# A second graph layer computed per tile in two parts, and a network's end split in two

### Which function is being tuned?

```python
edge_index = jnp.stack([src, dst])                      # 100000 edges, 3125 nodes of 128
h = jnp.maximum(_layernorm(x, axis=-1), 0.0)
x = x + _L0_gnn_ref(h, edge_index, ...)                 # two _priv_conv, widths 256 and 128
h = jnp.maximum(_layernorm(x, axis=-1), 0.0)
x = x + _L1_gnn_ref(h, edge_index, ...)                 # a graph U-net of nine gcn_conv
return x

def _priv_conv(h, src, dst, n, Wl, bl, Wr, scale):
    xn = _l2norm(h)
    agg = jax.ops.segment_sum(xn[src], dst, num_segments=n)
    h_norm = jnp.linalg.norm(h, axis=-1, keepdims=True)
    out = _l2norm(agg) * h_norm * scale
    out = out @ Wl + bl + h @ Wr
    return _l2norm(out)
```

### What does the change do?

The second layer of the fast branch gets functions of its own on three engines. TensorE projects the first eight tiles ahead of the row norms; the squares of both halves of the aggregate are taken per block on ScalarE and added on VectorE, so that the row norms need one product per tile. The l2 scale, residual, mean, centering, variance and scaling run per tile, with the sums as accumulators of the same instructions, in two parts of 12 and 13 tiles. The last convolution adds the bias after each pass; twelve tiles are transposed in the middle of the second pass, added and stored, and the other thirteen after it. The fast branch now stands in the If and the general one in the Else, on every engine; what the Else holds is unchanged and left out here.

```diff
+        agg_squares = region3[:, 0:PAD]
+        new_squares = region3[:, 5008:5008 + 3 * BLOCK].rearrange("p (r n) -> p r n", r=3)
+        own_rows = parts[:, 3200:6400].rearrange("p (t f) -> p t f", t=TILES)
...
         N_WEIGHTS = 15
+        OUT_EARLY = 3
+        OUT_TURN = 12
+        EARLY = 4
+        LN_PARTS = ((0, 12), (12, TILES))
...
+        def project_slot(g, k, n):
+            return psum[:, g % BLOCKS, 0:512].rearrange("p (k t f) -> p k t f", k=2, t=2)[:, k, 0:n, :]
...
+            def store_rows(early):
+                middle = 4 * OUT_EARLY * P
+                for c0, c1, groups in ((0, middle, early), (middle, whole, len(GROUPS4))):
+                    sp.wait_ge(final_ready, groups if groups else len(GROUPS4))
+                    sp.dma_start(out[c0:c1, :].rearrange("(t p) f -> p t f", p=P),
+                                 nodebuf[:, c0:c1].rearrange("p (t f) -> p t f", f=FEAT)).then_inc(stored, DMA)
+                sp.dma_start(out[whole:NODES, :], nodebuf[0:TAIL, whole:PAD]).then_inc(stored, DMA)
+            with sp.If(general < 1):
...
+            def second_layer(norm1):
+                v = nc.vector
+                step(v.memset(agg_squares[:, COLS:PAD], 0.0))
+                blocks_of(1, 0, BLOCKS, first_agg(agg1t[:, 0, :]))
+                for b0, b1 in ((0, 4), (4, BLOCKS)):
+                    blocks_of(2, b0, b1, first_agg(agg1t[:, 1, :]))
+                    for b in range(b0, b1):
+                        dve.wait_ge(sq_ready, 1 + BLOCKS + b + 1)
+                        block = agg_squares[:, b * BLOCK:(b + 1) * BLOCK]
+                        v.tensor_tensor(block, block, new_squares[:, b % 3, :], ALU.add).then_inc(squares_added, 1)
+                def take_rows(g):
+                    t0, n = GROUPS2[g]
+                    dve.wait_ge(proj_ready, TILES + g + 1)
+                    v.tensor_tensor(own_rows[:, t0:t0 + n, :], project_slot(g, 1, n),
+                                    bias1.rearrange("p (o f) -> p o f", o=1).broadcast_to((P, n, P)), ALU.add).then_inc(rows_taken, 1)
+                def combine(g0, g1):
+                    for g in range(g0, g1):
+                        if EARLY <= g + 1 < len(GROUPS2):
+                            take_rows(g + 1)
+                        t0, n = GROUPS2[g]
+                        dve.wait_ge(rows_taken, g + 1)
+                        for t in range(t0, t0 + n):
+                            v.scalar_tensor_tensor(tiles(out1)[:, t, :], project_slot(g, 0, n)[:, t - t0, :], factor[:, t:t + 1], own_rows[:, t, :],
+                                                   ALU.mult, ALU.add).then_inc(proj_done, 1)
+                def add_x(n):
+                    t0, t1 = LN_PARTS[n]
+                    length, inv, half, total = (tiny[:, k, t0:t1] for k in (6, 2, 11, 0))
+                    dve.wait_ge(ss_ready, 2 + n)
+                    step(v.tensor_scalar(length, tiny[:, 8, t0:t1], 1e-30, None, ALU.max))
+                    rsqrt(inv, length, half)
+                    step(v.tensor_scalar(inv, inv, 1e12, None, ALU.min))
+                    for t in range(t0, t1):
+                        x = tiles(nodebuf[:])[:, t, :]
+                        last = v.scalar_tensor_tensor(x, tiles(out1)[:, t, :], tiny[:, 2, t:t + 1], x, ALU.mult, ALU.add,
+                                                      accum_out=tiny[:, 0, t:t + 1])
+                    step(last)
+                    v.tensor_scalar(total, total, -1.0 / FEAT, None, ALU.mult).then_inc(centered, 1)
+                def scale_rows(n):
+                    t0, t1 = LN_PARTS[n]
+                    variance, inv, half, shift = (tiny[:, k, t0:t1] for k in (7, 4, 11, 9))
+                    dve.wait_ge(squared, 2 + n)
+                    step(v.tensor_scalar(variance, tiny[:, 1, t0:t1], 1.0 / FEAT, 1e-5, ALU.mult, ALU.add))
+                    rsqrt(inv, variance, half)
+                    v.tensor_tensor(shift, tiny[:, 0, t0:t1], inv, ALU.mult).then_inc(rns_ready, 1)
+                for g in range(EARLY):
+                    take_rows(g)
+                factor = agg_factor(1, norm1)
+                combine(0, LN_PARTS[0][1] // 2)
+                dve.wait_ge(x_again, 2 * DMA)
+                add_x(0)
+                combine(LN_PARTS[1][0] // 2, LN_LATE)
+                scale_rows(0)
+                combine(LN_LATE, len(GROUPS2))
+                add_x(1)
+                scale_rows(1)
             def layers(by_edges):
...
                     nc.vector.memset(agg1t[:, m, COLS:PAD], 0.0).then_inc(agg_zeroed, 1)
+                if not by_edges:
+                    second_layer(norm1)
+                    degrees(0, by_edges)
...
                     step(v.tensor_copy(last_real[:, lv - 1:lv], dcol[:, lv, 1, last:last + 1]))
+                def add_bias(c0, c1):
+                    if c1 == COLS:
+                        step(v.memset(agg_t[:, COLS:PAD], 0.0))
+                    v.tensor_scalar(agg_t[:, c0:c1], agg_t[:, c0:c1], vec(V_OUT_B), None, ALU.add).then_inc(out_ready, 1)
+                def add_rows(g):
+                    t0, n = GROUPS4[g]
+                    dve.wait_ge(final_turned, g + 1)
+                    v.tensor_tensor(nodebuf[:, t0 * P:(t0 + n) * P], nodebuf[:, t0 * P:(t0 + n) * P],
+                                    psum[:, g, 0:n * P] if g < OUT_EARLY else psum[:, g - OUT_EARLY, 0:n * P], ALU.add).then_inc(final_ready, 1)
...
                                                    ALU.mult, ALU.mult, accum_out=block_sums[:, b:b + 1]).then_inc(sums_out, 1)
+                        if kind == "out":
+                            dve.wait_ge(sums_out, before(C_BLOCKS, i) + b1)
+                            add_bias(COL_BLOCKS[0][b0][0], COL_BLOCKS[0][b1 - 1][0] + BLOCK)
+                            for g in range(OUT_EARLY if n == 0 else 0):
+                                add_rows(g)
+                    if kind == "out":
+                        break
...
-            with dve.If(general > 0):
-                layers(True)
+            with dve.If(general < 1):
+                layers(False)
+                unet()
             steps[0] = steps_before
             with dve.Else():
-                layers(False)
-                unet()
+                layers(True)
...
+            with act.If(general < 1):
+                for b in range(2 * BLOCKS):
+                    act.wait_ge(blocks_out, BLOCKS + b + 1)
+                    m, c0 = b // BLOCKS, b % BLOCKS * BLOCK
+                    if b >= BLOCKS + 3:
+                        act.wait_ge(squares_added, b - BLOCKS - 2)
+                    nc.scalar.activation(agg_squares[:, c0:c0 + BLOCK] if m == 0 else new_squares[:, b % BLOCKS % 3, :], agg1t[:, m, c0:c0 + BLOCK],
+                                         ACT.Square).then_inc(sq_ready, 1)
+                def unit_squares(n):
+                    for t in range(*LN_PARTS[n]):
+                        act.wait_ge(proj_done, TILES + t + 1)
+                        last = nc.scalar.activation(junk2[:, t, :], tiles(out1)[:, t, :], ACT.Square, accum_out=tiny[:, 8, t:t + 1])
+                    last.then_inc(ss_ready, 1)
+                def center_squares(n):
+                    act.wait_ge(centered, 2 + n)
+                    for t in range(*LN_PARTS[n]):
+                        last = nc.scalar.activation(junk2[:, t, :], tiles(nodebuf[:])[:, t, :], ACT.Square, bias=tiny[:, 0, t:t + 1],
+                                                    accum_out=tiny[:, 1, t:t + 1])
+                    last.then_inc(squared, 1)
+                def second_rows(n):
+                    act.wait_ge(rns_ready, 2 + n)
+                    for t in range(*LN_PARTS[n]):
+                        last = nc.scalar.activation(tiles(out1)[:, t, :], tiles(nodebuf[:])[:, t, :], ACT.Relu, bias=tiny[:, 9, t:t + 1],
+                                                    scale=tiny[:, 4, t:t + 1])
+                        if t % 4 == 3 or t == TILES - 1:
+                            last.then_inc(h2_ready, 1)
+                unit_squares(0)
+                center_squares(0)
+                unit_squares(1)
+                second_rows(0)
+                center_squares(1)
+                second_rows(1)
+                for g, (t0, n) in enumerate(GROUPS4):
+                    act.wait_ge(h2_turned, g + 1)
+                    nc.scalar.activation(nodes_t[:, t0 * P:(t0 + n) * P], psum[:, g % 4, 0:n * P], ACT.Copy).then_inc(h2t_ready, 1)
...
+            def second_layer():
+                def project_tiles(g):
+                    t0, n = GROUPS2[g]
+                    if g >= BLOCKS:
+                        pe.wait_ge(proj_done, TILES + 2 * (g - BLOCKS + 1))
+                    for k, rows, w in ((0, agg1t, wl1), (1, h1t, wr1)):
+                        for t in range(t0, t0 + n):
+                            for m in range(2):
```

(185 more changed lines are left out.)

### What did one profiled run look like?

The page is one execution under the profiler, slowest core; times in us unless marked ns, Lnnn a source line. Parts: engine busy times, 40 slices in busy tenths (PEclk is TensorE's granted clock), DMA queues, the critical chain, the costliest instruction groups (busy, mean ns, idle before and its releaser), DMA issues.

```text
span 1346.2 us, 17245 instructions
## 1 busy us (share of the span) xinstructions
PE 942.8 (70%) x7171; PEld 646.1 (48%) x7171; DVE 598.3 (44%) x1489; ACT 361.1 (27%) x712; POOL 107.4 (8%) x131
## 2 busy tenths in 40 slices
PE   0036998979599998949889655584343636699795
PEld 0025666657355558945455444453333434464453
DVE  4769999946900001860130165445535413011302
ACT  0127888942600001230010114431120112110300
POOL 1200000000000000000000005400320030510000
PEclk9999999998699995869989766785565769699898
DMA  7610000034000000010000117720410012300001
GB/s 264 198 50 21 2 1 1 1 150 158 0 1 1 0 0 0 3 50 1 0 0 0 49 29 223 208 103 0 112 43 0 1 37 89 72 13 0 0 0 48
DMA packets 45798, 65.17 MB, mean 48 GB/s; under 512 B 4434, under 2 KB 36881, under 8 KB 45070
## 3 DMA queue, kind: packets, MB, share of 16 engines
q1 hardware_dynamic: 36776, 45.02, 10.4%
q0 software_dynamic: 5024, 15.82, 4.3%
q10 hardware_dynamic: 3910, 3.12, 0.8%
HBM read 36.95 MB, written 36.57 MB: 55 GB/s over the span
## 4 chain that ended last, share of the span: by engine, by line
PE 51%; DVE 34%; ACT 5%; DMA 5%; issue 3%; POOL 2%; DVEq 0%; ACTq 0%; POOLq 0%; SPq 0%
PE psum L2202 24%; PE psum L1831 10%; DVE region L916 7%; DVE region L909 6%; PE psum L1840 2%; PE psum L1851 2%; POOL region L768 2%; PE psum L2178 2%; PE psum L2101 1%; DMA half_table<-region 1%; DVE region L1463 1%; DVE region L1287 1%; PE psum L2108 1%; PE psum L2067 1%; DVE region L864 1%
## 5 line engine op out<-in xcount | busy, mean ns | idle before, releaser
L2202 PE MATMUL psum<-adj,region 128*128 128x448 fp8e4 x1400 | 269.9, 354 | 1.6 <-DVE region L1448 1.6
L2202 PEld LDWEIGHTS psum<-adj,region 128*128 128x128 f16 x1400 | 137.1, 98 | 126.9 <-DVE region L1448 1.9
L1831 PE MATMUL psum<-adj,region 128*128 128x448 fp8e4 x700 | 134.4, 356 | 0.9 <-ACT region L1605 0.9
L1770 PE MATMUL psum<-region 128*128 128x200 bf16 (+2 forms) x1176 | 109.9, 228 | 31.4 <-DVE region L916 31.4
L1770 PEld LDWEIGHTS psum<-region 128*128 128x128 bf16 x1176 | 92.0, 98 | 69.1 <-DVE region L916 43.7
L1463 DVE SCALAR_TENSOR_TENSOR region<-psum,unfit,region 128x448 f32<-128x448 f32 (+2 forms) x42 | 25.6, 661 | 199.6 <-PE psum L2202 199.6
L1656 ACT ACTIVATE region<-psum 128x512 fp8e4<-128x512 f32 (+5 forms) x108 | 61.4, 610 | 195.6 <-PE psum L2112 67.1
L916 DVE TENSOR_TENSOR region<-iota_key,region 128x1200 bf16<-128x1200 bf16 x147 | 102.0, 756 | 0.0
L1448 DVE SCALAR_TENSOR_TENSOR region<-psum,dcol,region 128x128 f16<-128x128 f32 x120 | 33.8, 344 | 152.8 <-ACT region L1656 152.8
L1831 PEld LDWEIGHTS psum<-adj,region 128*128 128x128 f16 x700 | 68.8, 98 | 66.4 <-issue 2.2
L1575 ACT ACTIVATE adj<-psum 128x400 fp8e4<-128x400 f32 x196 | 88.3, 508 | 28.5 <-PE psum L1774 28.2
(11 more groups left out here) (308 smaller groups left out, 1225.0 us busy)
## 6 DMA issues: line engine op xcount, KB each, us to landing
adj_table<-adj SPq DMA_DIRECT2D x1, 10000.0 KB, 28.3
src_table<-in_src SPq DMA_DIRECT2D x1, 4656.0 KB
dst_table<-in_dst SPq DMA_DIRECT2D x1, 4656.0 KB
region<-dk_dram SPq DMA_DIRECT2D x2, 1568.0 KB, 8.0
adj_table<-region SPq DMA_DIRECT2D x1, 2704.0 KB, 10.5
half_table<-region SPq DMA_DIRECT2D x2, 832.0 KB, 6.6
node_table<-region SPq DMA_DIRECT2D x1, 1662.5 KB, 12.5
xs_dram<-region SPq DMA_DIRECT2D x1, 1600.0 KB, 5.2
```

The source lines that it names most:

```text
L1770: pe.matmul(psum[:, q % BUILD_BANKS, i * KEYS + k0:i * KEYS + k1], hot_lo[:, r, c, j, :, i], hot_key[:, r, c, j, k0:k1, i], start=(n == 0) ...
L1831: last = pe.matmul(psum[:, b, 0:BLOCK], weight(t, k), adj[:, t * PAD + b * BLOCK:t * PAD + (b + 1) * BLOCK], start=(t == 0 and k == 0), st ...
L2202: last = pe.matmul(psum[:, b, 0:width], here[:, t, k, :], rows, start=(t == 0 and k == 0), stop=(t == n_tiles - 1 and k == 1))
```

### What were the times without the change?

| | us |
|---|---|
| time, median of three (lowest, highest) | 1348.66 (1347.32, 1351.97) |
| the profiled execution's own time | 1347.95 |
| its span in the profile | 1346.2 |
| PE, DVE, ACT busy | 942.8, 598.3, 361.1 |
| 504.2 to 511.5: granted TensorE clock, PE busy | 0.66, 0.00 |
| 511.5 to 533.0: granted TensorE clock, PE busy | 0.50, 21.46 |
| 561.8 to 590.6: PE, DVE, ACT busy | 12.34, 25.15, 2.87 |
| 1337.3 to 1346.2: DMA share of its 16 engines | 0.62 |

### Did it help?

New time over old: 0.9709, so faster.

The kernel takes 1310.40 us (1300.91 to 1313.97), against 1348.37 before on the same chip: ratio 0.9709, interval 0.9685 to 0.9733, so 36 to 42 us less. The profiled spans are 1308.8 and 1346.2 us. Products are counted here as the profile lists them, with two records for each float32 product: the 25 norm products of the kernel after, one per tile, count as 50.

The account below looks back on a forecast made before the run. No engine was taken to bound the kernel where the change acts; it hands over in series. Savings of 25 (second layer), 4 (branch) and 4 (end) sum to 33, so 1348.7 becomes about 1316 us, range 1307 to 1327.

Parts of the forecast that it names:

- The largest part: Second layer, from the end of the second aggregation to the next convolution's first product: about 25 us saved of 92.4.
- the part for the branch: Used branch now falls through: VectorE's pause of 5.98 us with nothing to wait for should shrink by about 4.
- Products and factor: Second layer: 50 norm products instead of 100 take about 8 us, to 519.3; the factor takes 3.8, to 523.3.
- the alternation of the two parts with the transposes behind it: Second layer: 12 and 13 tiles alternate between VectorE and ScalarE; second part centered at 554, transposes and copies end near 571.
- The end: After the last pass: fewer transposes and adds, half the bias ahead, half the store's bytes; twelve transposes inside cost 2; net 4.
- The other side: Second layer: if per-tile instructions did not overlap, it would end near 615, the kernel near 1359 us; slower: chance 0.02.

### Why was the prediction right, and which terms were off?

The forecast was 1316 us with a range of 1307 to 1327; measured were 1310.4. The direction held, and 38 us were gained where the parts added up to 33. The largest part was too small, the part for the branch too large, and one loss was left out. By the traces the second layer gave 3.9 us more than forecast, the branch about 2 less, the next products at a lower clock 1.8 less, and about 3.6 came from elsewhere. That the total is so close is in part luck, since these partly cancel.

**The main cause.** The second layer, from the end of its aggregation to the first product of the next convolution, fell from 92.4 to 63.4 us. With this layer alone put back the kernel took 1340.5 us, 30 more than with the whole change. Of the 28.9 us that the trace shows, 20.6 come up to the end of the projections: TensorE's pause of 7.3 us, for the squares of the whole aggregate, is filled with projections, and the norm products fell from 21.5 to 8.5 us. Those 13.0 us are the half number and the clock together. A run with the products done twice shows their parts: its first fifty ran at the full granted clock and its second fifty at the half, 16.2 us together, while the same fifty at the full clock took 5.5 in the run with only the end put back, whose second layer is that of the changed kernel. So fifty products at the half clock cost 10.7 us, as they did before (21.5 for a hundred). Halving the number is worth 10.7 us, and the higher clock at the start the other 2.3 in the profiled execution, and 5.3 in one where it stays up for all fifty. The other 8.3 us come nearly all from VectorE and ScalarE working on two parts in turn: with one part of 25 tiles it took 38.25 us from the end of the projections to the first product, 7.6 more than in two parts, and hardly less than with the whole-array passes before (39.0). Each of these figures is from one execution, and the products' clock varies from one to the next.

**The layer's size.** The forecast saved about 25 us here; 28.9 were saved. Products and factor were sized well: norms ending 15.1 us after the aggregation were forecast, 15.7 came, and the factor took the 3.8 forecast (519.3 and 3.8 are 523.1, not 523.3, a slip that moves nothing). The term that was mis-sized is the alternation of the two parts with the transposes behind it, forecast to end 66.8 us after the aggregation: it ended after 63.45. The second part was centered 47.1 us after the aggregation instead of 49.8. Up to there the l2 squares took 0.29 us a tile and not 0.41, the residual 0.28 and not 0.3 to 0.35, a small step 0.21 and not 0.22; which of them gave how much of the 2.7 us is not taken apart. Behind it the second squares and the root were as forecast to 0.3 us, the scaling of 13 tiles took 5.1 us and not 4, and the last transposes and copies 3.4 and not 5. So the errors do not all go one way.

**What was left out.** In the last 14.3 us of the layer TensorE is busy for 6.8 and is granted half the clock; the next convolution's first 24 products then take 4.7 us, at a granted clock of 0.60, instead of 2.9 at 1.00. This takes 1.8 us of the gain back and was not in the sum.

**The branch.** With the fast branch moved into the If, about 4 us of VectorE's pause of 5.98 us behind the flag were forecast as gained. The pause vanished, but only 2.3 us were gained, since the last sums of the first layer on TensorE, and ScalarE's copy of them, end about 3 us after VectorE is ready. With the fast branch put back into the Else the pause returned at 5.98 us and 3.3 us were lost between the products ahead of the flag and ScalarE's squares; the times alone (1312.5 against 1310.4 us) don't resolve it. The step that failed is that the sum took VectorE's pause alone and left out what else the next instruction, ScalarE's squares, waits for. The Trainium skill ("Runtime: NRT & Kernel Launch", Instruction fetch mechanics) says that a taken branch whose target is not among the instructions already fetched forces a fetch of the target before execution goes on. The trace agrees in that VectorE paused 5.98 us in both kernels whose fast branch stands in the Else, and not where it stands in the If; that the pause is such a fetch, no row here shows.

**The end.** Forecast: 4 us net. In the trace it is 4.4: 5.7 less behind the last pass (12.7 instead of 18.4, of which the store, from its issue to the end of the span, is 6.1 instead of 8.9), and 1.3 for the twelve transposes inside it, which had been sized at 2. With the old end alone put back the stretch was 18.3 us again; the kernel took 1312.6 us, and its interval holds a loss of 0 as well as of 4.

**The other side.** Slower, 1359 us, needed per-tile instructions that don't overlap. They overlapped, and even with the layer norm in one part of 25 tiles the kernel took only 1317.7 us.

**Open.** From the first product to the end of the last pass, code that the change hardly touches, it took 731.2 us before and 730.7 after, although 1.8 for the clock and 1.3 for transposes were added. So about 3.6 us were gained elsewhere in it. Over all the kernels tried this stretch ran from 726.2 us (with the norm products done twice) to 732.6 (with the old second layer), a spread of 6.4 from one execution each. So the 3.6 may be no more than that spread; no run isolates it.

### What carries over to other kernels?

Where a short TensorE stage lies between two that wait on other engines, count its pauses and its clock together: here a pause of 7 us cost itself, and the products behind it ran 2 to 5 us longer at the half clock than without the pause. Replacing whole-array passes by tile-wise ones gained under 1 us here until two parts kept two engines busy at once; look for the overlap, not for the form. A stall that is taken away is worth only the distance to the next one that ends in the same place, so look at every input of the instruction behind it.

### What was not expected of the hardware?

- The granted clock fell while TensorE was busy without a break, with products of one column: during the 50 norm products it was 0.62 on average, coming from 1.00. With a pause of 1.6 us ahead of them they took 8.49 us against 8.51, in one execution each.
- When it falls differs between executions: the same fifty products took 5.49, 7.48, 8.4 and 8.5 us in different runs, so 3 us of this stretch can be the clock alone.
- On tiles of 128 by 128 the sum alone does not tell ScalarE's time: squared with a bias from SBUF and a sum, 0.39 us a tile with the read of the accumulator (5.12 for 13); squared with a sum and no bias, 0.29; scaled with scale and bias from SBUF, without a sum and to float32, 0.39 (5.11 for 13). The instructions themselves took 0.293, 0.386 and 0.478 us in this trace in the order no bias, bias, bias and scale, about 0.09 more for each operand from SBUF. The third differs from the others in output type as well, so for it the operand as the cause is not shown.
